# The value projection by Strassen's seven products, with the split of x moved behind it

### What is the reference?

```python
def reference(x, ctx, Wq, bq, Wkv, bkv, Wo, bo, W_base, b_base, lora_A, lora_B, router_W, router_b, prior, active):
    # x, ctx: (8, 128, 512); 32 query heads in 8 key/value groups, head width 128
    xn = layernorm(x)
    q = (xn @ Wq + bq).reshape(8, 128, 8, 4, 128)
    k, v = split(ctx @ Wkv + bkv, 2, axis=-1)          # 512 -> 1024 each
    scores = einsum("blkgd,bmkd->bkglm", q, k) / sqrt(128)
    o = einsum("bkglm,bmkd->blkgd", softmax(scores), v).reshape(8, 128, 4096)
    x = x + o @ Wo + bo
    return x + ffn(layernorm(x))                       # base matrix plus four gated low-rank experts
```

### What does the change do?

With batches 0 to 3 and 4 to 7 as the two halves of the rows, the halves of the 512 inner columns and the halves of the value columns as blocks, the value projection is computed by Strassen's scheme: seven products for each of four pairs of batches, product by product, each of two blocks of 128 inner rows and so 6 matmuls. Four of the products are summed in the banks of the query products (`vx_ps`), the other three in the banks of the jobs. The sums of context blocks and of weight blocks are made by VectorE, and split by ScalarE with GpSimd or VectorE. The outputs are joined from the banks by VectorE. Two key jobs stand between the second and the third product, the other ten behind the last. The new buffers of the values share their place with the split parts of x, so the first split of x waits for the last product and for the spill of all joined sums. The low part of the sums of x goes from GpSimd to VectorE, and the second half of the turned x has a buffer of its own.

```diff
...
-JOBS = ([("v", b) for b in range(B)] + [("k", n) for n in range(4)]
-        + [job for n in range(B) for job in (("v", B + n), ("k", 4 + n))] + [("k", n) for n in range(12, 16)])
-JOB_AT = {job: n for n, job in enumerate(JOBS)}
-EARLY_JOBS = 28
-JOB_BANK = [n % 4 for n in range(EARLY_JOBS)] + [2, 3, 2, 3]
-LATE_JOBS = {-3: (28, 29), -2: (30, 31)}
+V_ORDER = [1, 2, 6, 7, 4, 5, 3]
+V_PAIRS = B // 2
+V_DONE = len(V_ORDER) * V_PAIRS
+
+CTX_SUMS = [6, 7, 5, 3]
+
+
+K_ORDER = [(0, 0), (1, 0), (0, 1), (1, 1)] + [(g, half) for g in range(2, G) for half in range(2)]
+K_LAST = [K_ORDER.index((g, 1)) for g in range(G)]
+K_BANK = [0, 1] + [m % 4 for m in range(10)] + [2, 3, 2, 3]
+EARLY_K = 12
+LATE_JOBS = {-3: (12, 13), -2: (14, 15)}
+
+HIGH_K = {K_LAST[g - 2]: g for g in range(2, G)}
 ROWS = [0, 4, 1, 5, 2, 6, 3, 7]
 
-NORMS = {9: (4, 5), 11: (6, 7)}
-SPLITS = {11: 0, 14: 1, 18: 2, 21: 3}
-
-SWAPS, READS = {7: 0, 13: 1}, {9: 0, 17: 1}
+SPLITS = {2: 0, 3: 1, 5: 2, 6: 3}
...
+        with ExitStack() as values:
+            raw_v = sb("raw_v", [P, C, 2, HID], within=values)
+            one_ctx = sb("one_ctx", [P, 2, HALF], within=values)
+            two_wv = sb("two_wv", [P, 2, HID], within=values)
+            sc_hi = sb("sc_hi", [P, 2, 2, HALF], F32R, values)
+            sc_lo = sb("sc_lo", [P, 2, 2, HALF], F32R, values)
+            v_right = sb("v_right", [P, V_PAIRS, HID], within=values)
+            v_lower = sb("v_lower", [P, V_PAIRS, HID], within=values)
...
-            raw_v = sb("raw_v", [P, C, HID], within=first)
-            wv_hi = sb("wv_hi", [P, C, HID], F32R, first)
-            wv_lo = sb("wv_lo", [P, C, HID], F32R, first)
+            spare = sb("spare", [P, 4 * HID], within=first)
+            wv_hi = sb("wv_hi", [P, 2, 2, HID], F32R, first)
+            wv_lo = sb("wv_lo", [P, 2, 2, HID], F32R, first)
...
+        xt_next = spare[:, :].rearrange("p (a r k i) -> p a r k i", a=H, r=H, k=H)
...
+        vx_ps = [qx_ps[:, 0, :], qx_ps[:, 1, :], qy_ps[:, 0, :], qy_ps[:, 1, :]]
...
+        ctx_sum = {5: one_ctx[:, :, :], 6: two_ctx, 7: three_ctx, 3: two_ctx}
+
+        wv_raw = {1: wv_block(0, 0), 2: wv_block(1, 0), 6: two_wv[:, :, :], 7: wv_block(0, 1), 4: wv_block(1, 0),
+                  5: wv_block(0, 0), 3: wv_block(1, 1)}
...
+            def spill_second(w):
+
+                p = w % V_PAIRS
+                sp.wait_ge(vy_stored, V_PAIRS + w + 1)
+                src = (v_lower if w < V_PAIRS else v_right)[:, p, :]
+                sp.dma_start(kept_values(p + V_PAIRS if w < V_PAIRS else p, 1),
+                             src.rearrange("p (g n) -> p g n", g=H)).then_inc(sum_spilled, 16)
...
+            for w in range(V_PAIRS):
+                spill_first(w)
+            spill_k(0)
+            spill_k(1)
+            for j in range(4, B):
+                load_x(j)
+            swap_x(0)
+            for w in range(V_PAIRS, 2 * V_PAIRS):
+                spill_first(w)
+            read_x(0)
+            for w in range(V_PAIRS):
+                spill_second(w)
+            swap_x(1)
+            for w in range(V_PAIRS, 2 * V_PAIRS):
+                spill_second(w)
+            read_x(1)
+            for h in range(H):
+                load_q(0, h)
+            for m in range(2, EARLY_K):
+                spill_k(m)
+                if m in HIGH_K and HIGH_K[m] + 2 < G:
+                    load_wk(HIGH_K[m] + 2)
...
+            def low_ctx_sum(prod):
+                j = CTX_SUMS.index(prod)
+                pool.wait_ge(sc_hi_done, j + 1)
+                minus(sc_lo[:, j % 2, :, :], ctx_sum[prod], sc_hi[:, j % 2, :, :].bitcast(F32)).then_inc(sc_lo_done, 1)
...
-                pool.wait_ge(xhi_stored, 3 * i + 3)
-                minus(xn_lo[:, 3:7, :, cols], xt_sum[:, :, :, :], xn_hi[:, 3:7, :, cols].bitcast(F32)).then_inc(xlo_stored, 1)
...
+            low_k(0)
+            low_ctx_sum(6)
+            low_k(1)
+            low_ctx_sum(7)
             for b in range(4, B):
                 ctx_low(b)
-            low_k(0)
-            low_k(1)
             power(0, 2, 1)
             power(2, 2, 2)
-            for c in range(C):
-                low_v(c)
+            low_ctx_sum(5)
+            low_ctx_sum(3)
             power(4, 2, 3)
             power(6, 2, 4)
             low_k(2)
+            x_low(0)
             low_k(3)
-            x_low(0)
             x_low(1)
+            sums(0, "a")
             low_k(4)
-            sums(0, "a")
             x_low(2)
+            x_low(3)
             low_k(5)
+            low_q(0)
+            low_q(1)
             sums(0, "b")
-            x_low(3)
+            for n in range(2, 4):
+                low_q(n)
             low_k(6)
-            for n in range(RING):
+            for n in range(4, RING):
                 low_q(n)
             low_k(7)
...
+            def high_v(prod):
+                k = V_ORDER.index(prod)
+                if prod == 3:
+                    act.wait_ge(rawv_more[1], 32)
+                else:
+                    act.wait_ge(wv_step, {6: 2, 7: 3, 4: 4, 5: 1}[prod])
+                act.wait_ge(v_done, V_PAIRS * (k - 1))
+                copy(wv_hi[:, k % 2, :, :], wv_raw[prod]).then_inc(wv_hi_done, 1)
...
+            def store_vx(prod, p):
+
+                act.wait_ge(v_done, v_products(prod) - V_PAIRS + p + 1)
+                if prod == 7:
+                    act.wait_ge(first_spilled, 16 * V_PAIRS)
+                if prod == 4 and p >= 3:
+                    act.wait_ge(v_spilled[p % 3], v_spills(p % 3, p))
+                dst = {1: v_lower[:, p, :], 6: v_right[:, p, :], 7: v_lower[:, p, :], 4: vst[:, p % 3, :]}[prod]
+                copy(dst, vx_ps[p]).then_inc(vx_stored, 1)
...
+                if i == 0:
+                    act.wait_ge(v_done, V_DONE)
+                    act.wait_ge(sum_spilled, 16 * 2 * V_PAIRS)
...
+            for p in range(V_PAIRS):
+                store_vx(1, p)
+            high_k(0)
+            high_ctx_sum(6)
+            high_k(1)
+            high_v(6)
+            high_ctx_sum(7)
             split_ctx(4)
             split_ctx(5)
-            store_v(1)
+            act.wait_ge(bias_in, 16)
+            store_k(0)
+            high_v(7)
             split_ctx(6)
+            store_k(1)
             split_ctx(7)
-            store_v(2)
-            store_v(3)
-            high_k(0)
-            store_v(4)
-            high_k(1)
-            for m in range(5, B):
-                store_v(m)
-            for c in range(C):
-                high_v(1, c)
-            act.wait_ge(small_in, 6 * 16)
-            for n in range(B, EARLY_JOBS):
-                kind, m = JOBS[n]
-                if kind == "v":
-                    store_v(m)
-                else:
-                    store_k(m)
-                    if m % 2 and m // 2 + 2 < G:
-                        high_k(m // 2 + 2)
-                if n in SPLITS:
-                    split_x(SPLITS[n])
-                if n - 1 in SPLITS:
-                    split_sums(SPLITS[n - 1])
-                if n >= EARLY_JOBS - RING:
-                    high_q(n - EARLY_JOBS + RING)
-                if n == 22:
+            for p in range(V_PAIRS):
+                store_vx(6, p)
+            high_v(4)
+            high_ctx_sum(5)
+            for p in range(V_PAIRS):
+                store_vx(7, p)
+            high_v(5)
+            high_ctx_sum(3)
+            for p in range(V_PAIRS):
+                store_vx(4, p)
+            high_v(3)
+            act.wait_ge(small_in, 5 * 16)
+            for m in range(2, EARLY_K):
+                store_k(m)
+                if m in HIGH_K:
+                    high_k(HIGH_K[m])
+                if m in SPLITS:
+                    split_x(SPLITS[m])
+                    split_sums(SPLITS[m])
+                if m >= 7:
+                    high_q(m - 7)
+                if m == 9:
                     act.wait_ge(prior_picked, 1)
                     nc.scalar.activation(log_prior[:, :], qy_ps[:, 0, 0:E_ACT], ACT.Ln,
                                          bias=prior_eps[:, 0:1]).then_inc(prior_logged, 1)
                     nc.scalar.activation(exp_ahead[:, :], prior_eps[:, :], ACT.Exp)
+            for n in range(EARLY_K - 7, RING):
+                high_q(n)
...
+            def sum_wv(prod):
+
+                if prod == 5:
+                    dve.wait_ge(rawv_more[0], 32)
+                    dve.wait_ge(wv_lo_done, wv_lows(1))
+                    minus(wv_raw[5], wv_block(0, 1), wv_block(0, 0)).then_inc(wv_step, 1)
+                elif prod == 6:
+                    dve.wait_ge(rawv_more[1], 32)
+                    dve.wait_ge(wv_step, 1)
+                    minus(wv_raw[6], wv_block(1, 1), wv_raw[5]).then_inc(wv_step, 1)
+                elif prod == 7:
+                    minus(wv_raw[7], wv_block(1, 1), wv_block(0, 1)).then_inc(wv_step, 1)
+                else:
+                    dve.wait_ge(wv_step, 2)
```

(206 more changed lines are left out.)

128 lines of the change are left out of this document (51 added, 77 removed).

### What does the profiler show before the change?

How to read it: one execution, slowest core, us unless ns; L and a number is a source line. 1 busy time by engine, 2 the same in 40 slices (tenths; PEclk the granted TensorE clock), 3 DMA queues, 4 the chain that set the end, 5 groups by cost and what they waited for, 6 DMA issues and landing times.

```text
span 574.5 us, 8936 instructions
## 1 busy us (share of the span) xinstructions
PE 566.9 (99%) x2782; PEld 474.9 (83%) x2782; DVE 369.2 (64%) x655; ACT 328.9 (57%) x981; POOL 288.6 (50%) x296
## 2 busy tenths in 40 slices
PE   8999999999999999999999999999999999999997
PEld 6888888888888888888888888888888888878885
DVE  3773120477776778667776876676777667778654
ACT  5345466475757665566656466657665566654421
POOL 1558597664766483446525562636283413534331
PEclk9999999999999999999999999999999999999999
DMA  8978746346533653554446345543643536332301
GB/s 286 337 203 239 260 125 237 92 156 193 154 115 102 200 147 87 149 154 144 112 131 188 112 112 154 155 120 101 199 141 88 150 86 211 76 91 57 111 37 56
DMA packets 78258, 84.28 MB, mean 147 GB/s; under 512 B 8434, under 2 KB 51442, under 8 KB 77956
## 3 DMA queue, kind: packets, MB, share of 16 engines
q1 hardware_dynamic: 78212, 83.72, 49.4%
HBM read 54.33 MB, written 29.36 MB: 146 GB/s over the span
## 4 chain that ended last, share of the span: by engine, by line
PE 93%; DVE 4%; ACT 1%; DMA 1%; issue 1%; POOL 0%; SPq 0%; DVEq 0%; ACTq 0%
PE out_ps L1314 29%; PE score_ps L1288 9%; PE qx_ps L1226 5%; PE qx_ps L1225 5%; PE qx_ps L1224 5%; PE att_ps L1224 4%; PE att_ps L1226 4%; PE att_ps L1225 4%; PE qy_ps L1226 4%; PE qy_ps L1225 4%; PE qy_ps L1224 4%; PE score_ps L1224 2%; PE score_ps L1225 2%; PE score_ps L1226 2%; PE qy_ps L1387 2%; PE out_ps L1226 1%
## 5 line engine op out<-in xcount | busy, mean ns | idle before, releaser
L808 ACT ACTIVATE prob<-score_ps,neg_max 128x128 f32<-128x128 f32 x256 | 90.7, 366 | 132.0 <-DVE neg_max L1049 132.0
L564 POOL TENSOR_TENSOR wq_lo<-sum_q,wq_hi 128x256 fp32r<-128x256 f32 x64 | 53.3, 839 | 116.1 <-ACT wq_hi L711 116.0
L1314 PE MATMUL out_ps<-wo_hi,ot_hi 128*128 128x512 f32 x224 | 87.6, 391 | 0.0
L1314 PE MATMUL out_ps<-wo_hi,ot_lo 128*128 128x512 f32 x224 | 87.4, 390 | 0.0
L1314 PE MATMUL out_ps<-wo_lo,ot_hi 128*128 128x512 f32 x224 | 87.1, 389 | 0.0
L564 POOL TENSOR_TENSOR wq_lo<-raw_q,wq_hi 128x256 fp32r<-128x256 f32 x48 | 42.9, 902 | 34.8 <-ACT wq_hi L711 34.8
L1075 DVE SCALAR_TENSOR_TENSOR ot_lo<-att_ps,bias_v,ot_hi 128x512 fp32r<-128x512 f32 x64 | 47.0, 734 | 13.0 <-ACT ot_hi L821 11.6
L821 ACT ACTIVATE ot_hi<-att_ps,bias_v 128x512 fp32r<-128x512 f32 x64 | 44.9, 701 | 18.2 <-PE att_ps L1226 17.2
L985 DVE TENSOR_TENSOR pt_lo<-pt_raw,pt_hi 128x512 fp32r<-128x512 f32 x58 | 50.4, 868 | 6.0 <-ACT pt_hi L711 5.6
L1224 PE MATMUL qx_ps<-xn_hi,wq_hi 128*128 128x512 f32 x128 | 53.0, 414 | 0.0
L1084 DVE TENSOR_TENSOR y<-out_ps,y 128x512 f32<-128x512 f32 x64 | 43.4, 678 | 13.6 <-PE out_ps L1314 12.6
(11 more groups left out here) (202 smaller groups left out, 1360.7 us busy)
## 6 DMA issues: line engine op xcount, KB each, us to landing
pt_kept<-turned SPq DMA_DIRECT2D x256, 64.0 KB, 1.8
pt_raw<-pt_kept SPq DMA_DIRECT2D x64, 256.0 KB, 2.7
raw_q<-in_wq SPq DMA_DIRECT2D x32, 256.0 KB, 3.6
raw_o<-in_wo SPq DMA_DIRECT2D x32, 256.0 KB, 3.6
v_kept<-vst SPq DMA_DIRECT2D x16, 256.0 KB, 4.1
k_kept<-kst SPq DMA_DIRECT2D x12, 256.0 KB, 3.4
ctx_raw<-in_ctx_t SPq DMA_DIRECT2D x8, 256.0 KB, 5.6
raw_v<-in_wv SPq DMA_DIRECT2D x8, 256.0 KB, 5.0
```

What stands on the lines that cost most here:

```text
L564: return nc.gpsimd.tensor_tensor(dst, a, b, ALU.subtract)
L808: last = nc.scalar.activation(prob[:, h, :], score_ps[:, par, h * P:(h + 1) * P], ACT.Exp, bias=neg_max[:, par, h:h + 1], accum_out=exp_su ...
L1314: ins = nc.tensor.matmul(out_ps[:, :], s[:, par, cols], m, start=(h == 0 and i == 0), stop=(h == H - 1 and i == 2))
```

### How fast was the old version?

| what | value |
|---|---|
| time, median of 3 runs | 575.57 us (575.37 to 576.83) |
| profiled execution, its own time | 576.6 us |
| profiled execution, span | 574.5 us |
| PE busy | 566.9 us (99%) |
| DVE busy | 369.2 us (64%) |
| ACT busy | 328.9 us (57%) |
| POOL busy | 288.6 us (50%) |
| chain that ended last, share of PE | 93% |

### What was expected?

The prediction took TensorE to bound the kernel around the change. Its terms, -5.5 us of matmuls, +4.5 us of value-stage waits and +9 us behind, gave +8; with a little taken off, about 582 us, range 572 to 589 us.

### Did it help?

The edit cost 5.2% of the run time.

The changed kernel takes 605.85 us, median of 4 runs (605.33 to 606.43), beside 576.09 us before (575.37 to 576.83): a ratio of 1.0517 (95% interval 1.0498 to 1.0536), so 29.8 us slower. The time went ahead of the first query product: that one began at 85.6 us before and begins at 114.5 us now, 28.9 us later, and what follows takes nearly the same time in both.

What follows compares the result with a forecast made beforehand.

Steps and rivals of the forecast that it cites:

- The direction: Whole kernel: slower, given a chance of 0.72, against 0.22 for faster and 0.06 for no change.
- removed matmuls: Value projection on TensorE: 24 of 192 matmuls go, 24 x 0.23 = 5.5 us, all on the path.
- waits behind the values: Key jobs after the last product: 6 us of waiting, then another 3 us for groups 4 and 5.
- waits inside the value stage: Products after the second wait for weight differences split by ScalarE and VectorE: say 4 to 5 us in all.
- The fifth product in order (product 4): Value stage: the fifth product waits about 3 us for its low part, the others about 1.5 us.
- the second swap: Transfers of x: the last four spills are issued behind it; a spill lands 4.1 us after its issue.
- The split of x starts about 12 us after the last product: Behind the values: the split waits until all value sums are spilled, about 12 us after the last product.
- The allowance: Whole sum: a little taken off the +8, since such walks overstate waits, giving about 582 us.

### Why was the prediction wrong?

The forecast was slower by about 6 us, to 582 us and at most 589; the measured time is 605.85 us, 29.8 us slower. The direction held, and so did the terms for the removed matmuls and for the waits behind the values. The term for the waits inside the value stage failed (4 to 5 us forecast, 12.8 us measured), and the slow clock behind each wait was not in the sum. The sum kept TensorE as the path and added small waits to it; the path ran through VectorE and one transfer queue.

**Main cause.** The change ties the preparation of x and the ten late key jobs to the end of the values, and the end of the values to VectorE and to one transfer queue. The first split of x began at 44.8 us before and at 84.0 us after; the first query product moved with it, from 85.6 to 114.5 us. TensorE stood still for 23.9 us in six waits. Two causes were isolated. With only the spills (the copies of value results to HBM) issued ahead of the swaps (the transfers that turn x through HBM), the split began 12.6 us earlier and the kernel took 595.06 us, 10.8 us less. With VectorE's order changed too, nothing more was won (594.82 us). With GpSimd in addition writing zeros instead of subtracting tensors in SBUF, VectorE reached the end of its first four norms 8.55 us earlier and the kernel took 583.97 us, another 10.9 us less. So the loss is not a matter of order alone: that VectorE has too much to do beside GpSimd holds for the second part.

**24 matmuls fewer, 5.5 us: held as far as it goes.** The profile counts 2758 matmuls against 2782, at an unchanged 0.23 us. No run isolated the saving as time.

**Waits inside the value stage, 4 to 5 us: the step that failed.** They were 6.5, 3.2, 2.2 and 0.9 us, 12.8 in all. The fifth product in order (product 4) hardly waited at all, where I had put 3 us; the sixth (product 5) waited 3.2 us, since the low part of its weights stands on VectorE behind four norms.
- The 6.5 us before the first key job have no term in the forecast. The job waits for a join of products on VectorE, ahead of which stand five sums and a low part. The five sums measured 1.22, 1.22, 2.32, 3.20 and 2.29 us, so about 4 of the 6.5 us are the three long ones above 1.22 us each; the rest is the order on VectorE, and with the joins moved ahead of most sums 1.0 us of the wait was left. The Trainium skill, page "SBUF — State Buffer", section "Who interferes with whom", states that a VectorE instruction with two SBUF inputs and a GpSimd instruction that reads SBUF exclude each other, one blocking until the other is done, and that a GpSimd instruction which only writes does not stand in the way. The trace agrees: the ends of the two engines alternate, and with GpSimd writing zeros the same additions took 1.22 us.
- The last product's wait for its weights has no term of its own either. Their high part stands on ScalarE behind a store that needs a spilled buffer, and the spill stood on the queue behind the first swap of x, which waits for four norms: ScalarE idled 10.6 us, TensorE 2.2 us. The forecast follows the queue for the second swap and not for the first.

**The split of x starts about 12 us after the last product, and key jobs wait 6 and then 3 us: held.** It started 14 us after the last product's last matmul (69.8 to 84.0 us), and the two waits were 7.9 and 3.2 us. Moving the split behind the values in the old kernel, with its Strassen-free value jobs, cost 19.3 us. That includes a wait of 6.1 us for a late read-back and four low parts of sums on GpSimd that VectorE makes in the changed kernel, so it says that the move is costly and not how much of the 29.8 us it makes.

**The clock was not in the sum.** After each of the five long waits 7 to 12 matmuls ran at 0.43 instead of 0.23 us, some 48 x 0.2 = 10 us in all, against about 2 us at the start of the kernel before. Counted on TensorE up to the first query product, 5.5 us less of matmuls, 12.2 us more of waits in the value stage, 11.1 us of waits behind it and 7 to 8 us more at the slow clock make about 25 of the 28.9 us; the rest was not taken apart. With idle matmuls in four waits the clock stayed full from 50 to 90 us, but the seventh key job began only 0.4 us earlier. So up to there the slow matmuls were taken out of the next wait, and their 0.2 us each is a count and no separate cause. Behind the last wait the question is open, as my idle matmuls there were 3.3 us too many.

**The allowance.** I took 2 us off because such walks overstate waits. Here the walk understated them by 8 us in the value stage and left out the clock.

**What stays open.** With both orders changed and GpSimd's subtractions replaced by zeros the kernel is still 7.5 us above the one before (583.97 against 576.51 us). TensorE's waits of 5.2 us before the ninth key job and 3.2 us before product 3 are still there. The trace of that kernel puts the first down to the transfer queue: ScalarE stood 6.5 us for the spill of a key result that was stored by 60.0 us and issued only at 69.7 us, behind the second swap of x, the read-back and four loads. For product 3, the high part of the weights was ready at 41.9 us, but VectorE, busy with norms, row statistics and joins, reached the low part at 47.7 us. No run removed either wait. That run also made GpSimd's own instructions shorter, so turns and length are not told apart in all of its 10.9 us.

### What carries over to other kernels?

Fewer matmuls are worth their time only while TensorE stays the last to be ready: before giving it less to do, add up what the scheme gives to VectorE and GpSimd as one load where they take turns as here. Then follow each transfer queue past every instruction that waits, and see which buffer is freed only behind it; in this kernel the spills behind two swaps cost 10.8 us, and moving the swaps won it back. A better order on VectorE, which idled little, won nothing here; time was won when its instructions got shorter, without GpSimd's subtractions beside them.

### What did the runs show of the hardware?

- VectorE's additions with both inputs in SBUF and GpSimd's subtractions take turns: 1.22 us became 2.3 to 3.2 us, and GpSimd's 1.3 us became 2.3 us. Norms of 0.55 us beside a GpSimd subtraction took 1.98 and 1.76 us, and one beside a GpSimd write of zeros took 1.07 us, where the additions beside such writes kept their 1.22 us. A join with one input in PSUM kept its 0.68 us while GpSimd worked.
- Waits of TensorE of 2.2 to 7.9 us were each followed by a stretch at the lower level, 1.2 GHz (0.43 us for 512 columns). In 20 to 30 us the granted clock was 0.66.
